# Decay differences in row tiles of two banks, Silus in pairs, and the state-space phase's first weights fetched a phase earlier

## The chip, the cores and the metric

The kernel runs on one core of a Trainium2 chip. The metric is the device time of one execution in microseconds. A core has TensorE (PE, matmuls into PSUM), VectorE (DVE), ScalarE (ACT, activations by loaded tables), GpSimd (POOL) and SyncE (SP, here the queue that issues most DMAs). Each has its own instruction stream; they wait for one another on semaphores only.

## The reference

A network of two layers on x of 4 x 512 tokens with 256 features. The part that the change touches is layer 0, a Mamba-2 block gated by a feed-forward network:

```
xn = layernorm(x)
gate, x', B, C, dt = split(xn @ in_proj_w)
x', B, C = silu(conv1d(x', B, C) + conv_b);  dt = softplus(dt + dt_bias)
cum = cumsum(dt * -exp(A_log)) within a chunk
Y_diag[i] = sum over j <= i of (C_i . B_j) * exp(cum_i - cum_j) * dt_j * x'_j
Y_off[i]  = (C_i . state before the chunk) * exp(cum_i)
hidden = (Y_diag + Y_off + D * x') * silu(gate)
s = (hidden * rsqrt(mean(hidden^2)) * norm_w) @ out_proj_w
x = x + s * silu(ffn(xn))
```

There are 64 heads of 64 features with a state of 128. The kernel uses chunks of 128 tokens, which gives the same result. Layer 1, attention and a mixture of experts, follows and isn't touched. All is fp32; most matmuls are made of three fp32r products of a high and a low part.

## The kernel before

The program runs phase after phase, with a barrier between two: `front_phase` (0 to 197 us), `ssm_phase` (197 to 1239 us), `mamba_output_phase`, `layernorm_phase`, the router, attention and the experts.

`front_phase` has 32 steps, one for each of 4 batches and 8 tiles of the hidden dimension. In step n TensorE computes `hidden(n)` (12 fp32r matmuls of 512 columns into `pg` and `pu`) and `down(n - 2)` (12 of 256 columns into `po`). ScalarE and VectorE make `h`, `h_hi` and `h_lo` from these (`silu`, `gated`, `hidden_high`, `hidden_low`). Other work is set into steps by tables: `SPLIT_AT` splits weights, `TURN_AT` transposes the normalised tokens, `DT_AT` and `CONV_AT` project dt, B and C, `FIELD_AT` turns dt-derived tables. Two steps after its projection (`n - 2 in CONV_AT`), `turn_b` transposes B and multiplies it with C, for which it waits for ScalarE's `b_t` and `c_t`. `statistics` for batches 1 to 3 stands in step 0 on VectorE, `scales` and ScalarE's `deviation` in step 1.

`ssm_phase` treats 128 units, each a pair of heads (128 features) and a batch of 512 tokens: 16 duos of two pairs, 8 units each, even units for the first pair of a duo and odd ones for the second. `pipeline` lists for each engine the stages of a slot with their lags: `(y_diag, 3)` in slot j treats unit j - 3. The order of this list is the order in the engine's stream. The stages of a unit:

- `project_x`, `project_gate` (TensorE, 6 matmuls of 512 columns each, into the banks `px` and `pg`)
- `conv_first` (ScalarE) and `conv_taps` (VectorE, three instructions) on `px`, then `conv_silu` (ScalarE) to `xs`; `gate` (ScalarE, Silu) to `sg`
- `decay_difference` for heads e = 0, 1: `own` (the stationary operand, minus or plus one and the rows of cum) times `other` gives cum_i - cum_j with signs into the bank `pd`; SyncE's `cum_rows` fetches these rows. For e = 0 a matmul of `pick` and `later` adds a large negative number where j > i; for e = 1 ScalarE clamps by Relu. Then `decay` (Exp, in place) and `scores` (VectorE, times `cb_m`) to `m_t`. Both heads use the one bank, the second after the first's `scores`
- `transposes` (TensorE, `xs` into the bank `pt`), `x_times_dt` (VectorE) to `xdt`, `x_to_state` (GpSimd) to `xw`
- `y_diag` (TensorE, `xdt` and `m_t` into the bank `pyd`, each head in one half of the partitions), `direct_term` (VectorE) to `t2`
- `states`, `first_state`, `recurrence`, `y_off`, `off_term` (TensorE, ScalarE and VectorE, by the bank `ps`)
- `add_terms`, `gated`, `h_low`, `add_squares` (GpSimd); `h_high`, `squares` (ScalarE)
- `project_out` (TensorE, 12 matmuls of 256 columns into the two banks of `po`), `add_out` (VectorE, after odd units)

The eight banks of PSUM are `px`, `pg`, `pt`, `pyd`, `ps`, `pd` and the two of `po`. Exp and Silu lie in different tables of ScalarE; the stream of a slot has Exp, Exp, Silu, Silu, so two table loads. Weights of a duo are fetched by `weights` and split by `split_high` (ScalarE) and `split_low` (VectorE) in units 0 and 1, for the first duo inside this phase.

The orders of the three engines are:

```
pipeline(pe, (project_x, 0), (difference_first, 2), (y_off, 4), (project_gate, 0), (states, 3), (transposes, 2), (difference_second, 2), (project_out, 6), (y_diag, 3))
pipeline(act, (decay_first, 2), (split_high, -1), (out_weights_high, 0), (conv_first, 0), (squares, 6), (h_high, 5), (first_state, 3), (decay_second, 2), (gate, 0), (conv_silu, 1))
pipeline(dve, (off_term, 4), (scores_first, 2), (split_low, -1), (out_weights_low, 0), (conv_taps, 0), (recurrence, 3), (scores_second, 2), (add_out, 6), (x_times_dt, 2), (direct_term, 3))
```

## Time and profile before

| | |
|---|---|
| median of 3 runs | 1875.09 us (1874.92 to 1875.89) |
| profiled execution | 1872.85 us |
| its span, first to last instruction | 1870.9 us |
| mean granted clock of TensorE | 0.946 of full |
| busy in the span: TensorE, VectorE, ScalarE, GpSimd | 88%, 74%, 75%, 50% |
| state-space phase , steady part in stretches of 100 us (400 to 1200 us): TensorE, VectorE, ScalarE, GpSimd | 100%, 88 to 91%, 95 to 96%, 70 to 72% |

Spans and rows come from one profiled execution, with times from the span's start. A row of a timeline gives start, duration, engine, line, operation, output and inputs, shapes and count; in brackets stands the idle time of the engine before it, with what ended it. Rows of like instructions in succession are merged, and the duration is then from the first start to the last end. Ends of matmuls are modelled, and overlap the next start; the step from start to start is the measure. A matmul of full fp32 operands shows as two instructions. The granted clock is 1.0 where TensorE runs at its upper level of 2.4 GHz.

### The profile page before, as it was taken

What the parts mean: (1) busy time and instruction counts of PE and PEld (TensorE: products, weight loads), DVE (VectorE), ACT (ScalarE), POOL (GpSimd) and SP (SyncE); (2) the same over time, 40 slices, a digit from 0 to 9 for tenths busy, and PEclk for the clock granted to TensorE, in tenths of its full rate; (3) what the DMA queues carried; (4) which work ended last, traced back from release to release, by engine and by line L of the source; (5) the groups of instructions that cost most, each with busy time, mean ns of one, the idle gap of its engine ahead of it and who ended that gap; (6) DMA issues with size and microseconds to landing.
All of it is one profiled execution on the core that took longest, in us unless ns stands there. A gap on an engine that the chain in (4) does not pass through costs nothing. (4 is left out here: it accounts for less than half of the span.)

```text
span 1870.9 us, 40963 instructions
## 1 busy us (share of the span) xinstructions
...
## 2 busy tenths in 40 slices
...
DMA packets 155555, 148.28 MB, mean 79 GB/s; under 512 B 53191, under 2 KB 137934, under 8 KB 155346
## 3 DMA queue, kind: packets, MB, share of 16 engines
...
q14 instruction: 43, 0.35, 0.1%
...
## 5 line engine op out<-in xcount | busy, mean ns | idle before, releaser
L1009 DVE SCALAR_TENSOR_TENSOR ssm_y<-ssm_px,ssm_prm,ssm_y 128x511 f32<-128x511 f32 (+2 forms) x384 | 286.5, 746 | 14.9 <-ACT ssm_y L930 5.9
L1117 POOL TENSOR_TENSOR ssm_h_lo<-ssm_t,ssm_h_hi 128x512 fp32r<-128x512 f32 x128 | 165.7, 1295 | 96.7 <-ACT ssm_h_hi L976 96.7
L1105 POOL TENSOR_TENSOR ssm_t<-ssm_t 128x384 f32<-128x384 f32 x128 | 129.7, 1013 | 130.7 <-DVE ssm_t L1063 130.7
L1027 DVE SCALAR_TENSOR_TENSOR ssm_m_t<-ssm_pd,cb_m 128x512 f32<-128x512 f32 x256 | 175.1, 684 | 12.5 <-ACT ssm_pd L950 11.3
L1587 ACT ACTIVATE at_pe_<-at_sc,at_nm 128x128 f32<-128x128 f32 (+3 forms) x256 | 136.3, 546 | 49.2 <-DVE at_nm L1669 45.7
L950 ACT ACT_TABLE_LOAD x128 | 164.2, 1283 | 2.3
L1123 POOL TENSOR_TENSOR sq_acc<-sq_acc,ssm_sq 128x512 f32<-128x512 f32 x128 | 165.8, 1295 | 0.1
L1111 POOL TENSOR_TENSOR ssm_t<-ssm_t,ssm_sg 128x512 f32<-128x512 f32 x128 | 164.2, 1283 | 0.1
L937 ACT ACT_TABLE_LOAD x126 | 161.7, 1283 | 2.2
L950 ACT ACTIVATE ssm_pd<-ssm_pd 128x512 f32<-128x512 f32 x256 | 149.0, 582 | 8.0 <-PE ssm_pd L852 2.5
L1663 DVE TENSOR_REDUCE at_mx<-at_sc 128x1 f32<-128x128 f32 (+3 forms) x256 | 124.6, 487 | 37.4 <-PE at_sc L1472 35.6
L1096 POOL TENSOR_TENSOR ssm_xw<-ssm_xdt,ssm_tab 128x384 f32<-128x384 f32 x128 | 106.5, 832 | 85.8 <-DVE ssm_xdt L1018 85.8
L54 PE MATMUL ssm_po<-ssm_wo_hi,ssm_h_hi 128*128 128x256 f32 x512 | 142.7, 279 | 3.6 <-POOL ssm_h_lo L1117 3.6
L55 PE MATMUL ssm_po<-ssm_wo_lo,ssm_h_hi 128*128 128x256 f32 x512 | 142.4, 278 | 0.0
L56 PE MATMUL ssm_po<-ssm_wo_hi,ssm_h_lo 128*128 128x256 f32 x512 | 142.4, 278 | 0.0
L876 PE MATMUL ssm_pyd<-ssm_m_t,ssm_xdt 128*64 128x128 f32 x2048 | 140.1, 279 | 0.0
L1063 DVE TENSOR_TENSOR ssm_t<-ssm_ps,ssm_er 128x384 f32<-128x384 f32 x128 | 71.2, 557 | 93.4 <-PE ssm_ps L895 93.1
L54 PE MATMUL ssm_px<-xt_hi,ssm_w_hi 128*128 128x512 f32 x256 | 115.1, 450 | 21.8 <-DVE ssm_w_lo L992 16.4
L1053 DVE SCALAR_TENSOR_TENSOR ssm_S<-ssm_S,ssm_tab,ssm_ps 128x64 f32<-128x64 f32 x512 | 119.7, 275 | 7.0 <-ACT ssm_S L962 2.5
...
L876 PEld LDWEIGHTS ssm_pyd<-ssm_m_t,ssm_xdt 128*64 128x64 f32 x2048 | 109.2, 136 | 17.2 <-issue 0.7
L1483 PE MATMUL at_tp<-ident,at_pe_ 128*128 128x128 f32 x640 | 114.3, 277 | 4.3 <-ACT at_pt_ L1596 1.1
...
## 6 DMA issues: line engine op xcount, KB each, us to landing
ssm_er<-ecum SPq DMA_DIRECT2D x256, 96.0 KB, 2.7
...
```

Source lines behind the costliest of these rows:

```text
L54: pe.matmul(out, w_hi[k], x_hi[k], start=(k == 0 and not seeded), stop=False, skip_group_check=part)
L55: pe.matmul(out, w_hi[k], x_lo[k], start=False, stop=False, skip_group_check=part)
L56: last = pe.matmul(out, w_lo[k], x_hi[k], start=False, stop=(k == n - 1 and not more), skip_group_check=part)
L876: last = pe.matmul(pyd[e * HD:(e + 1) * HD, t], xdt[:, j % R, c * P + e * HD:c * P + (e + 1) * HD], m_t[:, j % R, e, t], start=True, stop= ...
L937: act.activation(sg[:, j, :], pg[:, :], ACT.Silu).then_inc(gate_done, 1)
L950: act.activation(pd[:, :], pd[:, :], ACT.Exp, scale=(1.0, -1.0)[e]).then_inc(exp_done, 1)
L1009: dve.scalar_tensor_tensor(y[:, j % 2, i:SEQ], px[:, 0:SEQ - i], prm[:, j, 3 - i:4 - i], y[:, j % 2, i:SEQ], ALU.mult, ALU.add).then_inc(t ...
L1027: dve.scalar_tensor_tensor(m_t[:, j % R, e, :], pd[:, :], 1.0, cb_m[:, c:c + CPB, :].rearrange("p c i -> p (c i)"), ALU.min, ALU.mult)\
L1111: pool.tensor_tensor(h[:, j % R, :], t2[:, j % R, :], sg[:, j, :], ALU.mult).then_inc(h_ready, 1)
L1117: pool.tensor_tensor(h_lo[:, j % 2, :], h[:, j % R, :], h_hi[:, j % 2, :].bitcast(F32), ALU.subtract)\
L1123: pool.tensor_tensor(sq_acc[:, j // 2, :], sq_acc[:, j // 2, :], sq[:, j % 2, :], ALU.add).then_inc(acc_done, 1)
L1587: act.activation(pe_[:, u % 4, 0:n], sc[u % 4][:, 0:n], ACT.Exp, bias=nm[:, i, h:h + 1], accum_out=rs[:, i, h:h + 1]).then_inc(exp_done, 1)
```

## The change

It has five parts.

1. `w_xg` of the first duo goes to buffers `first_raw`, `first_hi`, `first_lo` that outlive the front phase. The front phase fetches them after its own weights, and splits them in step 26 (ScalarE) and step 28 (VectorE). `ssm_phase` uses these buffers for its weights; its waits and splits for the first duo are gone.
2. In the front phase `TURN_AT` is a step later, `statistics` stands in step 1, `scales` and `deviation` in step 2, `turn_b`, `take_b` and `take_cb` three steps after the projection, and the second `turn_field` in step 22 for 21.
3. Both heads' differences are computed with the sign cum_j - cum_i, clamped by one Relu and taken to Exp with scale -1. `pd` has two banks. Head e has its rows at the partitions 32 e to 32 e + 9 of `own` and `other`, so that each matmul reads 10 partitions; the matmul of `later` and `pick` is gone. GpSimd sets up `other`; VectorE sets up `own` alone. The rows are fetched by four transfers a unit for two. Relu, Exp and `scores` each treat 1,024 columns, and `scores` is a product without the minimum.
4. `transposes` and `y_diag` share the bank `pty`: `y_diag` of unit n waits for `xdt` of unit n + 1, and `transposes` for `t2` of unit n - 2.
5. The orders of the engines' stages are new. ScalarE treats `conv_silu` of two units and `gate` of two units in even slots.

```diff
@@ front_phase
-        TURN_AT = {2: (2, 3), 3: (4, 5), 4: (6, 7)}
+        TURN_AT = {3: (2, 3), 4: (4, 5), 5: (6, 7)}
-        FIELD_AT = {17: 0, 21: 1}
+        FIELD_AT = {17: 0, 22: 1}
...
+            sp.wait_ge(w_lo_done, DYN + KT)
+            sp.dma_start(first_raw[:, :], w_xg[0:2].rearrange("e p n -> p e n")).then_inc(first_in, 16)
             sp.wait_ge(scal["last"], 1)
...
-                if n - 2 in CONV_AT:
-                    turn_b(CONV_AT[n - 2])
+                if n - 3 in CONV_AT:
+                    turn_b(CONV_AT[n - 3])
...
+                if n == 26:
+                    first_high()
...
+                if n == 28:
+                    first_low()
...
-                if n == 0:
+                if n == 1:
                     statistics(1, 1, BATCH)
@@ ssm_phase
-        px, pg, pt, pyd, ps, pd = (pb(n) for n in ("px", "pg", "pt", "pyd", "ps", "pd"))
-        po = pb("po", CPB * DM)
+        px, pg, pty, ps = (pb(n) for n in ("px", "pg", "pty", "ps"))
+        pd, po = pb("pd", (2, SEQ)), pb("po", (CPB * DM,))
...
-                if j < 2:
-                    pe.wait_ge(w_ready, 2 * k + j + 1)
+                if j < 2 and not first(k):
+                    pe.wait_ge(w_ready, 2 * k + j - 1)
...
-                wait(pe, m_ready, 2 * (n - 1) + e)
-                if e == 0:
-                    pe.matmul(pd[:, :], pick[:, :], later[:, :, :].rearrange("p c t -> p (c t)"), start=True, stop=False)
-                pe.matmul(pd[:, :], own[:, r, e, :], other[:, r, e, :], start=(e == 1), stop=True).then_inc(d_ready, 1)
+                wait(pe, m_ready, n - 1)
+                for e in range(2):
+                    rows = slice(RG * e, RG * e + 2 + 2 * CPB)
+                    last = pe.matmul(pd[:, e, :], own[rows, r, :], other[rows, r, :, :].rearrange("s c t -> s (c t)"),
+                                     start=True, stop=True)
+                last.then_inc(d_ready, 1)
...
 def transposes
-                wait(pe, xdt_ready, n - 1)
+                wait(pe, t2_done, n - 2)
...
 def y_diag
-                pe.wait_ge(m_ready, 2 * n)
-                pe.wait_ge(xdt_ready, n)
+                pe.wait_ge(m_ready, n)
+                if isinstance(k, int) and N(k, j) == PAIRS * BATCH:
+                    pe.wait_ge(xdt_ready, n)
+                else:
+                    pe.wait_ge(xdt_ready, n + 1)
                 wait(pe, t2_done, n - 1)
...
-                if e == 1:
-                    act.activation(pd[:, :], pd[:, :], ACT.Relu).then_inc(relu_done, 1)
-                    act.wait_ge(relu_done, N(k, j))
-                act.activation(pd[:, :], pd[:, :], ACT.Exp, scale=(1.0, -1.0)[e]).then_inc(exp_done, 1)
+            def clamp(k, j):
+                act.wait_ge(d_ready, N(k, j))
+                act.activation(pd[:, :, :], pd[:, :, :], ACT.Relu).then_inc(relu_done, 1)
+
+            def decay(k, j):
+                act.wait_ge(relu_done, N(k, j))
+                act.activation(pd[:, :, :], pd[:, :, :], ACT.Exp, scale=-1.0).then_inc(exp_done, 1)
...
-                dve.scalar_tensor_tensor(m_t[:, j % R, e, :], pd[:, :], 1.0,
-                                         cb_m[:, c:c + CPB, :].rearrange("p c i -> p (c i)"), ALU.min, ALU.mult)\
-                   .then_inc(m_ready, 1)
+                dve.tensor_tensor(m_t[:, j % R, :, :], pd[:, :, :],
+                                  cb_m[:, c:c + CPB, :].rearrange("p c i -> p (c i)").unsqueeze(1).broadcast_to([P, 2, SEQ]),
+                                  ALU.mult).then_inc(m_ready, 1)
...
+            pipeline(pe, (project_x, 0), (y_off, 4), (project_gate, 0), (differences, 2), (states, 3), (transposes, 2),
+                     (project_out, 6), (y_diag, 3))
...
+            pipeline(act, (out_weights_high, 0), (even(conv_silu), 2), (odd(gate), 1), (split_high, -1), (conv_first, 0), (odd(conv_silu), 1),
+                     (squares, 5), (h_high, 5), (even(gate), 0), (clamp, 2), (first_state, 3), (decay, 2))
...
+            pipeline(dve, (split_low, -1), (off_term, 4), (out_weights_low, 0), (conv_taps, 0), (x_times_dt, 2), (recurrence, 3), (odd(add_out), 6),
+                     (direct_term, 3), (scores, 2))
...
+            pipeline(pool, (x_to_state, 3), (add_squares, 7), (gated, 5), (add_terms, 4), (h_low, 5))
```

How the instructions then stand is shown for the three engines that the prediction speaks of, each in the steady part of the state-space phase. First TensorE, from the end of `project_x` to the start of `project_out` (rows of `project_gate` are left out); `ssm_pd` are the differences, `ssm_ps` with `c_t` is `y_off` and with `b_tok` `states`, and the transposes read `ident`. Before:

```order
L851 MATMUL ssm_pd<-ssm_later,ssm_pick 128x512
L852 MATMUL ssm_pd<-ssm_other,ssm_own 128x512
L895 MATMUL ssm_ps<-c_t,ssm_S 128x128 x3
L54 MATMUL ssm_pg<-xt_hi,ssm_w_hi 128x512
...
L886 MATMUL ssm_ps<-ssm_xw,b_tok 128x128 x3
L865 MATMUL ssm_pt<-ident,ssm_xs 128x128 x4
L852 MATMUL ssm_pd<-ssm_other,ssm_own 128x512
L54 MATMUL ssm_po<-ssm_wo_hi,ssm_h_hi 128x256
```

And now, with 4 rows of `project_gate` left out:

```order
L917 MATMUL ssm_ps<-c_t,ssm_S 128x128 x3
L54 MATMUL ssm_pg<-xt_hi,first_hi 128x512
...
L56 MATMUL ssm_pg<-xt_hi,first_lo 128x512
L875 MATMUL ssm_pd<-ssm_other,ssm_own 128x512 x2
L908 MATMUL ssm_ps<-ssm_xw,b_tok 128x128 x3
L884 MATMUL ssm_pty<-ident,ssm_xs 128x128 x4
L54 MATMUL ssm_po<-ssm_wo_hi,ssm_h_hi 128x256
```

Here the weights of `project_gate` are read from `first_hi` and `first_lo`. The matmul of `later` is gone, the two differences stand together ahead of `states`, and nothing stands any more between the transposes and `project_out`.

ScalarE, before, one slot from a table load to the same one of the next slot; `ssm_y` is `conv_first`, `ssm_xs` `conv_silu`, `ssm_sg` `gate`, and `ssm_pd` Relu or Exp:

```order
L950 ACT_TABLE_LOAD
L950 ACTIVATE ssm_pd<-ssm_pd 128x512
L930 ACTIVATE ssm_y<-ssm_px,ssm_prm 128x512
L982 ACTIVATE ssm_sq<-ssm_t 128x512
L976 ACTIVATE ssm_h_hi<-ssm_t 128x512
L962 ACTIVATE ssm_S<-ssm_ps 128x128
L948 ACTIVATE ssm_pd<-ssm_pd 128x512
L950 ACTIVATE ssm_pd<-ssm_pd 128x512
L937 ACT_TABLE_LOAD
L937 ACTIVATE ssm_sg<-ssm_pg 128x512
L943 ACTIVATE ssm_xs<-ssm_y 128x512
L950 ACT_TABLE_LOAD
```

And now, an even slot, up to its exponent:

```order
L963 ACT_TABLE_LOAD
L963 ACTIVATE ssm_xs<-ssm_y 128x512
L957 ACTIVATE ssm_sg<-ssm_pg 128x512
L950 ACTIVATE ssm_y<-ssm_px,ssm_prm 128x512
L963 ACTIVATE ssm_xs<-ssm_y 128x512
L997 ACTIVATE ssm_sq<-ssm_t 128x512
L991 ACTIVATE ssm_h_hi<-ssm_t 128x512
L957 ACTIVATE ssm_sg<-ssm_pg 128x512
L967 ACTIVATE ssm_pd<-ssm_pd 128x1024
L977 ACTIVATE ssm_S<-ssm_ps 128x128
L971 ACT_TABLE_LOAD
L971 ACTIVATE ssm_pd<-ssm_pd 128x1024
```

In the odd slot behind it are `conv_first`, `squares`, `h_high`, Relu, `first_state` and Exp, with no table load.

VectorE, before, one slot with `add_out` (`out_acc`) from `off_term` (`ssm_t<-ssm_ps`) on; `ssm_m_t` are the scores, `ssm_y` the taps, `ssm_xdt` is `x_times_dt` and `ssm_t<-ssm_xs` `direct_term`:

```order
L1063 TENSOR_TENSOR ssm_t<-ssm_ps,ssm_er 128x384
L1027 SCALAR_TENSOR_TENSOR ssm_m_t<-ssm_pd,cb_m 128x512
L1009 SCALAR_TENSOR_TENSOR ssm_y<-ssm_px,ssm_prm,ssm_y 128x511
L1009 SCALAR_TENSOR_TENSOR ssm_y<-ssm_px,ssm_prm,ssm_y 128x510
L1009 SCALAR_TENSOR_TENSOR ssm_y<-ssm_px,ssm_prm,ssm_y 128x509
L1053 SCALAR_TENSOR_TENSOR ssm_S<-ssm_S,ssm_tab,ssm_ps 128x64 x4
L1027 SCALAR_TENSOR_TENSOR ssm_m_t<-ssm_pd,cb_m 128x512
L1073 TENSOR_TENSOR out_acc<-ssm_po,out_acc 128x1024
L1018 TENSOR_TENSOR ssm_xdt<-ssm_pt,ssm_tab 128x512
L1042 SCALAR_TENSOR_TENSOR ssm_t<-ssm_xs,ssm_prm,ssm_pyd 128x512
```

And now:

```order
L1072 TENSOR_TENSOR ssm_t<-ssm_ps,ssm_er 128x384
L1024 SCALAR_TENSOR_TENSOR ssm_y<-ssm_px,ssm_prm,ssm_y 128x511
L1024 SCALAR_TENSOR_TENSOR ssm_y<-ssm_px,ssm_prm,ssm_y 128x510
L1024 SCALAR_TENSOR_TENSOR ssm_y<-ssm_px,ssm_prm,ssm_y 128x509
L1033 TENSOR_TENSOR ssm_xdt<-ssm_pty,ssm_tab 128x512
L1062 SCALAR_TENSOR_TENSOR ssm_S<-ssm_S,ssm_tab,ssm_ps 128x64 x4
L1080 TENSOR_TENSOR out_acc<-ssm_po,out_acc 128x1024
L1051 SCALAR_TENSOR_TENSOR ssm_t<-ssm_xs,ssm_prm,ssm_pty 128x512
L1042 TENSOR_TENSOR ssm_m_t<-ssm_pd,cb_m 128x1024
```

`x_times_dt` has moved ahead of `recurrence` but stands behind the three taps, and the one `scores` ends the slot.

## Rows read from the trace of the kernel before

**Rows 1.** Windows view, one 100 us stretch: busy us of each engine, instructions, clock.
```profile
500.00:600.00 100.00, 100.00 (x749) 87.64 (x746) 90.17 (x166) 96.59 (x148) 70.89 (x64) 1.00 0.18 45
```

**Rows 2.** Timeline of TensorE, one slot: start us, us, engine, line, operation, count.
```profile
303.76 0.50 PE L54 MATMUL ssm_px<-xt_hi,ssm_w_hi 128*128 128x512 f32 x1
...
305.26 0.40 PE L851 MATMUL ssm_pd<-ssm_later,ssm_pick 128*128 128x512 f32 x1
305.49 0.39 PE L852 MATMUL ssm_pd<-ssm_other,ssm_own 128*128 128x512 f32 x1
305.73 0.83 PE L895 MATMUL ssm_ps<-c_t,ssm_S 128*128 128x128 f32 x6
306.31 0.48 PE L54 MATMUL ssm_pg<-xt_hi,ssm_w_hi 128*128 128x512 f32 x1
...
308.81 0.48 PE L852 MATMUL ssm_pd<-ssm_other,ssm_own 128*128 128x512 f32 x1
...
310.31 0.28 PE L55 MATMUL ssm_po<-ssm_wo_lo,ssm_h_hi 128*128 128x256 f32 x1
310.43 0.28 PE L56 MATMUL ssm_po<-ssm_wo_hi,ssm_h_lo 128*128 128x256 f32 x1
310.64 1.09 PE L876 MATMUL ssm_pyd<-ssm_m_t,ssm_xdt 128*64 128x128 f32 x16
311.66 0.50 PE L54 MATMUL ssm_px<-xt_hi,ssm_w_hi 128*128 128x512 f32 x1
312.00 0.39 PE L55 MATMUL ssm_px<-xt_lo,ssm_w_hi 128*128 128x512 f32 x1
```

**Rows 3.** Timeline of TensorE, start of the last slot that projects.
```profile
1201.41 0.50 PE L54 MATMUL ssm_px<-xt_hi,ssm_w_hi 128*128 128x512 f32 x1
```

**Rows 4.** Timeline of ScalarE, the same slot.
```profile
305.13 1.28 ACT L950 ACT_TABLE_LOAD   x1
306.43 0.58 ACT L950 ACTIVATE ssm_pd<-ssm_pd 128x512 f32<-128x512 f32 x1
...
309.33 0.58 ACT L948 ACTIVATE ssm_pd<-ssm_pd 128x512 f32<-128x512 f32 x1 [0.39 <-PE ssm_pd L852]
```

**Rows 5.** Timeline of ScalarE, an activation of 1,024 columns from PSUM.
```profile
192.25 1.02 ACT L472 ACTIVATE ffn_og<-ffn_po 128x1024 f32<-128x1024 f32 x1 [2.95 <-PE ffn_po L56]
```

**Rows 6.** Timeline of VectorE, the same slot.
```profile
303.72 0.68 DVE L1018 TENSOR_TENSOR ssm_xdt<-ssm_pt,ssm_tab 128x512 f32<-128x512 f32 x1
...
307.07 0.68 DVE L1027 SCALAR_TENSOR_TENSOR ssm_m_t<-ssm_pd,cb_m 128x512 f32<-128x512 f32 x1
307.73 2.32 DVE L1009 SCALAR_TENSOR_TENSOR ssm_y<-ssm_px,ssm_prm,ssm_y 128x511 f32<-128x511 f32 x3
...
311.45 1.21 DVE L1073 TENSOR_TENSOR out_acc<-ssm_po,out_acc 128x1024 f32<-128x1024 f32 x1
```

**Rows 7.** Timeline, start of the state-space phase; brackets give idle time and releaser.
```profile
197.54 0.53 POOL L1125 MEMSET ssm_flags<- 128x512 f32 x1 [194.27 <-POOLq L44]
...
201.49 6.44 DVE L1085 TENSOR_SCALAR ssm_other<-ssm_flags 128x512 fp32r<-128x512 f32 x4 [2.18 <-POOL ssm_flags L1133]
...
208.58 0.79 PE L54 MATMUL ssm_px<-xt_hi,ssm_w_hi 128*128 128x512 f32 x1 [16.36 <-DVE ssm_w_lo L992]
```

**Rows 8.** Timeline of TensorE, its longer waits in the front phase.
```profile
26.91 1.97 PE L344 MATMUL ffn_side<-ident,ffn_x 128*128 128x128 f32 x8 [3.11 <-DVE ffn_x L594]
...
81.53 0.66 PE L402 MATMUL ffn_side<-ident,ffn_b_t 128*128 128x128 f32 x4 [2.61 <-ACT c_t L494]
...
107.13 0.66 PE L402 MATMUL ffn_side<-ident,ffn_b_t 128*128 128x128 f32 x4 [4.33 <-ACT c_t L494]
```

**Rows 9.** Timeline of ScalarE, first convolution step of the third and the seventh unit.
```profile
223.34 0.77 ACT L930 ACTIVATE ssm_y<-ssm_px,ssm_prm 128x512 f32<-128x512 f32 x1
...
252.90 0.77 ACT L930 ACTIVATE ssm_y<-ssm_px,ssm_prm 128x512 f32<-128x512 f32 x1
```

170 lines of the change are left out of this document (75 added, 95 removed).

## The prediction

> **What bounds the kernel now.** I read the windows view first. In the state-space phase TensorE is busy for all of a 100 us stretch at the full granted clock, ScalarE for 96.59 us of it and VectorE for 90.17 [rows 1]. A busy share of matmuls is modelled, so I then read the timeline of one slot, to see whether matmuls follow one another at their own pace. They do: from the first projection at 303.76 to the next slot's at 311.66 no engine is waited for, and the two 0.23 us steps 305.26, 305.49, 305.73 are what a 512-column matmul takes [rows 2]. The slot of that timeline is 7.90 us. The mean slot is (1201.41 - 303.76) / 114 = 7.87 us [rows 2, 3], 114 being the slots between these two. So TensorE sets the steady pace, and ScalarE, though nearly full, only sets it where TensorE has less to do: while the pipeline fills and drains. Outside the loop I looked for waits of TensorE. The largest here is the 16.36 us ahead of the first projection at 208.58 [rows 7]; in the front phase there are 3.11, 2.61 and 4.33 us [rows 8].
>
> **Part 1, the phase's first weights come ready.** Before, TensorE starts at 208.58, though the first engines of the phase run at 197.54 [rows 7]. In between the weights are fetched and split, and VectorE makes the four copies of `other` from 201.49 for 6.44 us ahead of its part of the split. The change fetches and splits them in the front phase, and the first `project` has no wait left. TensorE can start some 0.15 us after 197.54: 208.58 - 197.69 = 10.9 us. What the front phase pays is one activation of 1,024 columns, 1.02 us by [rows 5], and one VectorE instruction, 1.21 us by [rows 6]. Both engines idle longer than that in each of its last steps (ScalarE waits 2.95 us ahead of the row in [rows 5]), and TensorE reads their product two steps later: nothing. What is late next is the cumulative rows. GpSimd now makes five flag steps and two copies, by its 0.53 us row [rows 7] and an estimate of 0.7 to 1.3 us for each other one some 6 us, so to about 203.5; three slots later, after 209, TensorE wants them. Covered. Term: **-11**, bounds -11 and -6 (if GpSimd's copies or the four transfers take 5 us more).
>
> **Part 2, the front phase's order.** The statistics of the later tiles move from step 0 to step 1, their turns from steps 2 to 4 to steps 3 to 5, and `turn_b` and its evictions from two steps after the projection to three. TensorE's 2.61 us wait for `c_t` goes whole: by then a further step of matmuls lies between (12 of 0.23 and 12 of 0.12 us by the spacings of [rows 2], 4.2 us). The 4.33 us one becomes a shorter wait in `down`, since VectorE is still behind with the softplus: about 1.5 us stay. The 3.11 us one becomes about 2: the statistics start a step later than before, the turn too. That is 2.6 + 2.8 + 1.1 = 6.5; VectorE and ScalarE must keep up from there and give back about 1.5. Term: **-5**, bounds -8 and 0.
>
> **Part 3, the steady slot on TensorE.** Three things change in it.
> The matmul of `later` and `pick` goes: -0.23 us [rows 2], with nothing in its place, since clamping with Relu on both heads makes the mask needless.
> The two difference matmuls stand next to each other, read 10 partitions each (from 0 and from 32) instead of 128 and write two banks. A row of that form isn't in the trace. The nearest is `y_diag`, whose 128x64 tiles lie in two halves of the array: its 16 instructions have 15 spacings in 1.09 - 0.28 = 0.81 us, 0.054 each, where full-width ones (6 in 0.83, so 0.11) take twice that for as many columns [rows 2]. So tiles side by side do run at once. I take the second matmul as starting 0.07 us after the first and not 0.23: -0.16; bounds -0.23 and 0.
> The array's tiling must be changed on the way in and out. Again `y_diag` shows it: the last product before it is followed after 0.21 us where 0.12 is usual (310.31 to 310.43 to 310.64), +0.09; from its start to the second projection matmul at 312.00 are 1.36 us, of which 16 x 0.054 + 0.23 = 1.10 are work, +0.26 [rows 2]. Together 0.35, some of it the tail of the last pair; I take +0.30, bounds 0 and 0.35.
> The Trainium skill, "TensorEngine Tiling", Key Properties under Tiling Modes, says that changing the tiling mode, not merely the tile, drains TensorE, and that different tiles may compute in parallel. The trace agrees on both, by the 0.35 us and the 0.054 us above. By the drain alone the slot would gain 0.23 and lose 0.35, which is rival (b) below; by the parallel tiles alone it would gain 0.39.
>
> **Part 4, the other engines in the steady slot.** ScalarE: one of two table loads a slot goes, -1.28 [rows 4]; two exponents and a Relu of 512 columns (0.58 each) become an exponent and a Relu of 1,024, about 1.0 each [rows 4, 5], +0.3. But the work is now uneven: an even slot holds four Silus and both loads, some 8.4 us, an odd one 3.9. By laying them along TensorE's slot, the even one starts 1.1 us early and ends 0.4 us late, and the odd one takes that up. VectorE: two `scores` of 0.68 become one of about 1.2 [rows 6]; without `add_out` it has 6.0 us a slot and with it 7.1, and the splits of weights add 0.26 on average, so it fits in 7.8.
> The new order adds two close waits. `y_diag` now waits for `x_times_dt` of the *next* unit, since both use the bank `pty`. In my layout the turns end at 5.45 us of the slot, VectorE then needs 0.68, so 6.1, and TensorE comes to `y_diag` at 6.7: 0.6 us to spare. Queued behind it on TensorE is the whole next slot. In the slots where VectorE splits weights its taps (2.32 us) end a microsecond later and 0.2 us is lost; where ScalarE splits the output weights first, an odd gate is 0.3 us late for the next projection. Per eight slots 0.4 us: **+0.05** a slot, bounds 0 and +0.15.
> SyncE issues 8 transfers a slot for 6; it waits most of a slot anyway, and the rows are fetched two slots ahead. Nothing.
> Sum for a slot: -0.23 - 0.16 + 0.30 + 0.05 = -0.04, over the 122 full slots **-5**; bounds from the terms: -0.46 x 122 = -56 and +0.27 x 122 = +33.
>
> **Part 5, filling and draining.** Between the convolution steps of the third and the seventh unit lie 29.56 us, 7.4 a slot [rows 9], although `project_out` isn't there yet and TensorE has 6 us of work: ScalarE sets this pace. It is 1 us lighter now, but the loop difference, Relu, exponent, scores, next difference is still there with a load in every other slot. I lay it out at 6.6 a slot: -0.8 x 4 = -3. The draining slots with exponents are two: **-1**. Bounds for both: -7 and 0.
>
> **The sum.** -11 - 5 - 5 - 3 - 1 = -25. The profiled execution took 1872.85 us (span 1870.9, 1.95 around it): 1848. The median of the three runs is 2.2 above it, so the forecast for the median is **1850 us**.
>
> **Rivals.**
> (a) The tile change is cheap. For it: part of the 0.26 us behind `y_diag` may be its own last pair, and full-precision matmuls of 128 columns follow here, not the projection. Against it: the 0.09 in front has no such excuse. With 0.10 instead of 0.30 the slot gains 0.24: -29 - 20 = -49, **1826**. Where there is neither overlap nor change the slot gains 0.18 and the time is 1833.
> (b) The pair doesn't overlap and both changes cost in full: -0.23 + 0.35 + 0.05 = +0.17, +21 us, against -20 elsewhere: **1876**, no change. With half of the overlap it is 1866. For it: no row shows tiles of rows overlapping, only tiles of columns.
> (c) Slower: the shared bank `pty`. Turn, `x_times_dt` and `y_diag` now form a chain through VectorE within one slot, and VectorE comes to `x_times_dt` only after `off_term` and the 2.32 us of taps. It decides as soon as VectorE starts the taps more than 0.9 us later than I have it (3.0 us into the slot), which is when `scores` of the slot before ends past 3.3. Then the lateness feeds itself, as VectorE's own waits for TensorE move along. At 0.5 us a slot it is +61 - 25 = +36, **1911**. Against it: VectorE's 6.9 us of mean work.
> (d) The early start isn't worth 11 us, as the third slot waits for the rows: +5, **1855**, within the forecast's range.
>
> **How the numbers follow.** The forecast with (d) 0.50 (1838 to 1863), (a) 0.25, (b) 0.17, of which half lies below 1871, (c) 0.08. A measurement of this kernel tells 0.2% from nothing, 3.75 us. Slower than 1878.8: (c) and a little of (b), 0.10. Within: the middle of (b), 0.07. Faster 0.83. The range that leaves 2 in 10 out reaches down to (a), 1824, and up into (b), 1870.
>
> **What would show it.** First projection of the phase at about 192.7 us and not 208.58. In the slot: 0.07 or 0.23 us between the two rows of L875; a space before and behind them; the wait of `ssm_pty` at the diagonal product for VectorE, which should be under 0.1 us a slot on average. The mean slot should be 7.83; above 7.95 (b) holds, above 8.1 (c), under 7.7 (a). ScalarE's table loads fall by half, and idle time appears on it. What would make me wrong most cheaply is the 0.30 us: each 0.1 us of it is 12 us of the time.

## The result and the profile after

| | before | after |
|---|---|---|
| median | 1875.01 us (1874.03 to 1875.89, 4 runs) | 1860.82 us (1856.42 to 1862.06, 4 runs) |
| ratio | | 0.992, 95% interval 0.990 to 0.994 |
| profiled execution, its span | 1872.85, 1870.9 | 1862.06, 1860.4 |
| busy in the span: TensorE, VectorE, ScalarE, GpSimd | 88%, 74%, 75%, 50% | 89%, 74%, 69%, 50% |
| first `project_x` of the state-space phase | 208.58 | 189.95 |
| seventh `project_x` | 248.38 | 229.32 |
| last `project_x` | 1201.41 | 1186.01 |
| start of the next phase | 1240.50 | 1226.88 |

The change gains 14 us. Read from place to place, the difference is: -18.6 before the first projection, -0.4 over the six slots in which the pipeline fills, **+3.7** over the 121 slots from the seventh projection to the last, +1.8 over the drain. That is -13.6 at the end of the state-space phase. The phases behind it aren't touched and took 630.4 us before and 633.5 after; over the fourteen profiles of this study they lie between 627.9 and 638.8 in no order, so I leave that part out. So the gain stands ahead of the loop, and the loop, which the change is mostly about, loses.

The windows view, the stretch of [rows 1] (busy us of TensorE, its weight loads, VectorE, ScalarE and GpSimd, with the number of instructions):

```profile
500.00:600.00 100.00, 99.73 (x737) 82.28 (x737) 87.94 (x153) 82.48 (x121) 70.39 (x64) 1.00 0.16 41
```

TensorE is still busy all the time, with 12 instructions less in 100 us; ScalarE has fallen from 96.59 to 82.48 us and VectorE from 90.17 to 87.94. The timeline of TensorE in one slot, which answers to [rows 2], and the view of line 875 (shortest, median and longest duration in ns):

```profile
506.27 0.50 PE L54 MATMUL ssm_px<-xt_hi,first_hi 128*128 128x512 f32 x1
...
509.60 0.40 PE L56 MATMUL ssm_pg<-xt_hi,first_lo 128*128 128x512 f32 x1
509.93 0.50 PE L875 MATMUL ssm_pd<-ssm_other,ssm_own 10*128 10x512 f32 x2
510.36 0.94 PE L908 MATMUL ssm_ps<-ssm_xw,b_tok 128*128 128x128 f32 x6
511.13 0.60 PE L884 MATMUL ssm_pty<-ident,ssm_xs 128*128 128x128 f32 x4
...
513.07 1.09 PE L898 MATMUL ssm_pty<-ssm_m_t,ssm_xdt 128*64 128x128 f32 x16
514.10 0.50 PE L54 MATMUL ssm_px<-xt_hi,first_hi 128*128 128x512 f32 x1
```

```profile
L875 PE MATMUL ssm_pd<-ssm_other,ssm_own x256: 467/495/498, 205.5 to 1202.5; 10*128 10x512 f32 x128
```

This slot takes 514.10 - 506.27 = 7.83 us. The two differences show in one row of 0.50 us, and each of them lasts 0.495: they start together, 3 to 4 ns apart by their start times in all 128 pairs, so they overlap in full. The change of tiling shows in the steps of 0.33 ahead of them (509.60 to 509.93; 0.23 is usual), of 0.43 behind them (509.93 to 510.36; again 0.23 is usual) and of 0.77 for the six of `states` (0.67 where all is full height). Seven of the eight slots of a duo are like this. The eighth, slot 6, takes 8.43 us, in each of the 16 duos. Timelines of ScalarE, TensorE and VectorE in one slot 6:

```profile
291.68 0.91 ACT L984 ACTIVATE ssm_wo_hi<-ssm_wo_raw 128x256 fp32r<-128x256 f32 x2 [0.67 <-PE ssm_po L56]
292.61 1.28 ACT L963 ACT_TABLE_LOAD   x1
...
292.54 0.50 PE L54 MATMUL ssm_px<-xt_hi,first_hi 128*128 128x512 f32 x1
...
295.07 0.50 PE L54 MATMUL ssm_pg<-xt_hi,first_hi 128*128 128x512 f32 x1 [0.21 <-ACT ssm_sg L957]
...
299.94 1.09 PE L898 MATMUL ssm_pty<-ssm_m_t,ssm_xdt 128*64 128x128 f32 x16
300.96 0.50 PE L54 MATMUL ssm_px<-xt_hi,first_hi 128*128 128x512 f32 x1
...
296.94 2.30 DVE L1024 SCALAR_TENSOR_TENSOR ssm_y<-ssm_px,ssm_prm,ssm_y 128x511 f32<-128x511 f32 x3
299.16 0.68 DVE L1033 TENSOR_TENSOR ssm_xdt<-ssm_pty,ssm_tab 128x512 f32<-128x512 f32 x1
```

ScalarE splits the output weights first in this slot (L984). It waits 0.67 us for `project_out` of the slot before, which still reads the old ones, and the table load, the odd `conv_silu` and the odd gate come late; `project_gate` waits 0.21 us for that gate. Further on `x_times_dt` starts at 299.16, 6.6 us after `project_x` where 5.5 is usual, and the diagonal product behind it at 299.94.

The start of the phase, GpSimd and TensorE:

```profile
189.91 0.53 POOL L1122 MEMSET ssm_flags<- 128x512 f32 x1 [186.65 <-POOLq L44]
...
193.61 1.17 POOL L1131 CAST ssm_other<-ssm_flags 128x512 fp32r<-128x512 f32 x2
...
189.95 0.77 PE L54 MATMUL ssm_px<-xt_hi,first_hi 128*128 128x512 f32 x1 [5.40 <-PEq L44]
```

The 16.36 us of [rows 7] are 5.40, and nothing but the barrier is waited for.

### The profile page after: what moved, and what is told of

Same layout as the page of the kernel before. It is cut to its first block and busy times, and to the rows that moved or that the text cites. A ratio compares the mean times of both kernels' runs of the same rounds, so it can differ in the third digit from the quotient of the medians.

```text
span 1860.4 us, 40348 instructions
## 1 busy us (share of the span) xinstructions
PE 1648.2 (89%) x11431; PEld 1333.3 (72%) x11431; DVE 1369.4 (74%) x2953; ACT 1277.1 (69%) x2399; POOL 931.1 (50%) x935
## 5 line engine op out<-in xcount | busy, mean ns | idle before, releaser
L950 ACT ACTIVATE ssm_y<-ssm_px,ssm_prm 128x512 f32<-128x512 f32 x128 | 99.5, 777 | 129.8 <-PE ssm_px L56 129.8
L1120 POOL TENSOR_TENSOR sq_acc<-sq_acc,ssm_sq 128x512 f32<-128x512 f32 x128 | 164.1, 1282 | 0.1
L967 ACT ACTIVATE ssm_pd<-ssm_pd 128x1024 f32<-128x1024 f32 x128 | 129.8, 1014 | 43.4 <-PE ssm_pd L875 43.4
L54 PE MATMUL ssm_po<-ssm_wo_hi,ssm_h_hi 128*128 128x256 f32 x512 | 154.4, 302 | 4.9 <-POOL ssm_h_lo L1114 4.9
L1042 DVE TENSOR_TENSOR ssm_m_t<-ssm_pd,cb_m 128x1024 f32<-128x1024 f32 x128 | 155.9, 1218 | 2.1 <-ACT ssm_pd L971 2.1
L898 PE MATMUL ssm_pty<-ssm_m_t,ssm_xdt 128*64 128x128 f32 x2048 | 140.1, 279 | 4.0 <-issue 2.0
L971 ACT ACTIVATE ssm_pd<-ssm_pd 128x1024 f32<-128x1024 f32 x128 | 130.7, 1021 | 0.7
L1051 DVE SCALAR_TENSOR_TENSOR ssm_t<-ssm_xs,ssm_prm,ssm_pty 128x512 f32<-128x512 f32 x128 | 95.1, 743 | 43.6 <-PE ssm_pty L898 43.6
L898 PEld LDWEIGHTS ssm_pty<-ssm_m_t,ssm_xdt 128*64 128x64 f32 x2048 | 109.7, 136 | 22.0 <-issue 7.4
L54 PE MATMUL ssm_px<-xt_hi,first_hi 128*128 128x512 f32 x256 | 115.0, 449 | 8.5 <-PEq L44 5.4
L908 PE MATMUL ssm_ps<-ssm_xw,b_tok 128*128 128x128 f32 x768 | 119.6, 292 | 1.8 <-DVE ssm_t L1072 1.8
```

Of the source, the lines that this page charges most:

```text
L54: pe.matmul(out, w_hi[k], x_hi[k], start=(k == 0 and not seeded), stop=False, skip_group_check=part)
L898: last = pe.matmul(pty[e * HD:(e + 1) * HD, t], xdt[:, j % R, c * P + e * HD:c * P + (e + 1) * HD], m_t[:, j % R, e, t], start=True, stop= ...
L971: act.activation(pd[:, :, :], pd[:, :, :], ACT.Exp, scale=-1.0).then_inc(exp_done, 1)
L1042: dve.tensor_tensor(m_t[:, j % R, :, :], pd[:, :, :], cb_m[:, c:c + CPB, :].rearrange("p c i -> p (c i)").unsqueeze(1).broadcast_to([P, 2, ...
L1120: pool.tensor_tensor(sq_acc[:, j // 2, :], sq_acc[:, j // 2, :], sq[:, j % 2, :], ALU.add).then_inc(acc_done, 1)
```

## The experiments

Each kernel is the changed one or the one before with the edit that its heading names. "First", "seventh" and "end" are the first and seventh `project_x` and the start of the next phase in the profile; slots are from start to start of `project_x`. The kernel before was timed again beside the experiments, with medians of 1875.5 to 1877.7 us, and each ratio is to the runs beside it.

| | median, us | ratio to before, interval | first | seventh | usual slot | slot 6 | end |
|---|---|---|---|---|---|---|---|
| before | | | 208.58 | 248.38 | 7.87 | 7.89 | 1240.5 |
| after | 1860.8 | 0.992, 0.990 to 0.994 | 189.95 | 229.32 | 7.83 | 8.43 | 1226.9 |
| e1 | 1860.7 | 0.991, 0.989 to 0.993 | 190.41 | 232.32 | 7.83 | 8.42 | 1231.3 |
| e2 | 1852.8 | 0.986, 0.984 to 0.989 | 190.51 | 232.41 | 7.83 | 7.82 | 1219.5 |
| e11 | 1851.2 | 0.987, 0.985 to 0.989 | 189.60 | 227.41 | 7.83 | 7.83 | 1214.7 |
| e3 | 1840.9 | 0.981, 0.979 to 0.983 | 189.26 | 226.75 | 7.67 | 8.42 | 1209.0 |
| e4 | 1887.1 | 1.006, 1.004 to 1.008 | 189.48 | 227.96 | 8.05 | 8.52 | 1252.7 |
| e5 | 1829.1 | 0.975, 0.973 to 0.977 | 188.95 | 226.45 | 7.67 | 7.67 | 1195.3 |
| e6 | 1826.1 | 0.973, 0.972 to 0.975 | 189.35 | 226.84 | 7.67 | 7.67 | 1193.0 |
| e12 | 1828.4 | 0.974, 0.973 to 0.976 | 189.14 | 226.65 | 7.67 | 7.67 | 1193.0 |
| e7 | 1871.0 | 0.998, 0.996 to 0.999 | 199.33 | 245.27 | 7.87 | 7.89 | 1238.6 |
| e8 | 1868.0 | 0.995, 0.993 to 0.997 | 200.77 | 239.03 | 7.87 | 7.89 | 1230.9 |
| e9 | 1865.0 | 0.993, 0.991 to 0.995 | 197.57 | 237.28 | 7.88 | 7.88 | 1229.4 |
| e10 | 1856.1 | 0.990, 0.987 to 0.994 | 189.09 | 227.27 | 7.88 | 7.88 | 1219.2 |

### e1: ScalarE's split of the output weights behind the odd gate

```diff
-            pipeline(act, (out_weights_high, 0), (even(conv_silu), 2), (odd(gate), 1), (split_high, -1), ...
+            pipeline(act, (even(conv_silu), 2), (odd(gate), 1), (out_weights_high, 0), (split_high, -1), ...
```

> The changed kernel with one edit: ScalarE treats out_weights_high behind the two conv_silu/gate stages of slot 6 instead of ahead of them. In the changed kernel's trace slot 6 of each duo takes 8.43 us from project_x to project_x where the others take 7.83. Theory A, two things end together: ScalarE waits for project_out and the odd gate is late (0.45 us of the 0.60), but VectorE's own chain (scores of slot 5 end at 294.7, off_term 0.48, out_weights_low 1.56, taps 2.22, x_times_dt to 299.84) ends just as late without it, 7.30 us after project_x at 292.54. Then this edit alone gives nothing: slot 6 stays at 8.3 to 8.45, the wait before project_gate goes (0.21 to under 0.05), and the wait of the diagonal product grows by 0.4. Time 1859 to 1861. Theory B, ScalarE alone is the cause: slot 6 falls to 7.98 or below, 7 us less, 1853.

Slot 6 stayed at 8.42. The same slot 6 on ScalarE, TensorE and VectorE:

```profile
296.34 0.90 ACT L984 ACTIVATE ssm_wo_hi<-ssm_wo_raw 128x256 fp32r<-128x256 f32 x2
...
295.54 0.50 PE L54 MATMUL ssm_px<-xt_hi,first_hi 128*128 128x512 f32 x1
...
297.62 0.48 PE L54 MATMUL ssm_pg<-xt_hi,first_hi 128*128 128x512 f32 x1
...
302.94 1.09 PE L898 MATMUL ssm_pty<-ssm_m_t,ssm_xdt 128*64 128x128 f32 x16 [0.53 <-issue]
...
302.15 0.68 DVE L1033 TENSOR_TENSOR ssm_xdt<-ssm_pty,ssm_tab 128x512 f32<-128x512 f32 x1
```

ScalarE is on time and `project_gate` waits for nothing, but the diagonal product starts 7.40 us after `project_x`, as in the changed kernel, now behind a wait of 0.53. Theory A holds: two late chains end together, and mending one shows nothing. (The fill of this execution, to the seventh projection, took 2.5 us more than the changed kernel's: TensorE's granted clock was 0.58 and 0.57 from 212 to 220 us, where it was 1.00 in the changed kernel.)

### e2 and e11: both chains of slot 6, in two ways

e2 treats the output weights in halves, and has e1's order of ScalarE; e11 only moves the two stages in the orders:

```diff
@@ e2, ScalarE: one half in unit slot 5, one in 6; project_out waits for its own
-                if j == 6:
+                if j in (5, 6):
+                    e = j - 5
...
-                    wait(act, out_done, UNITS * k)
+                    wait(act, out_done, UNITS * k - 1 + e)
@@ e2, VectorE
-            ... (out_weights_low, 0), (conv_taps, 0), (x_times_dt, 2), (recurrence, 3), ...
+            ... (out_low_even, 0), (conv_taps, 0), (x_times_dt, 2), (recurrence, 3), (out_low_odd, 0), ...
@@ e11, VectorE, with e1's order of ScalarE
-            pipeline(dve, (split_low, -1), (off_term, 4), (out_weights_low, 0), (conv_taps, 0), ...
+            pipeline(dve, (split_low, -1), (out_weights_low, 0), (off_term, 4), (conv_taps, 0), ...
```

> The changed kernel, with the output weights of a duo split in two halves: ScalarE makes the first head pair's high part in slot 5, where project_out of unit 6 is done and ScalarE idles ahead of conv_first, and the second's in slot 6 behind the odd gate; VectorE makes the first low part ahead of the taps of slot 6 (0.8 us for 1.6), the second behind recurrence; project_out of units 0 and 1 each wait for their own half. Theory A: both of the late chains of slot 6 go, slot 6 falls from 8.43 to 7.83 to 7.9, mean of a duo from 7.903 to 7.83 to 7.84; 121 slots give 8 to 9.6 us: 1851 to 1853. Rival: the slot of 8.43 comes from the chain through the shared bank pty, which VectorE enters late after any additional work in slots 5 to 7; then the loss only moves to slot 5 or 7 and the mean stays above 7.87, time above 1857.

> The first experiment (ScalarE's out_weights_high behind the odd gate; slot 6 stayed at 8.42) with one more move: VectorE treats out_weights_low ahead of off_term instead of behind it, the two halves still together. In the changed kernel's trace the first half takes 0.48 us from 295.38, the second 1.25 us from 295.77, while GpSimd's add_terms runs from 295.54 to 296.73; in the kernel with the halves apart each of all 32 takes 0.48, and none starts while add_terms runs. Theory: the second half is held up by GpSimd (both read and write SBUF only), some 0.77 us, and add_terms can only start behind off_term. Ahead of off_term GpSimd is idle, both halves take 0.48 (0.39 steps), VectorE comes to x_times_dt 6.3 us after project_x at the latest, and slot 6 falls from 8.42 to 7.83; all 32 instructions at 0.48. Time 1851 to 1853. Rival: two in a row take 1.6 us for a reason of their own (the row of 257 elements, the second's operands); then slot 6 is 8.1 to 8.2 and the time 1857.

Both give 7.82 to 7.83 in slot 6 and about 1852 us: the whole loss of slot 6 is mended, and stays away from slots 5 and 7 (7.82 to 7.83 too). Why `out_weights_low` had cost VectorE 1.56 us for two short instructions is seen in the changed kernel, on VectorE and GpSimd, each read in a stretch that keeps rows apart:

```profile
295.38 0.48 DVE L1014 SCALAR_TENSOR_TENSOR ssm_wo_lo<-ssm_wo_raw,ssm_wo_hi 128x256 fp32r<-128x256 f32 x1
...
295.77 1.25 DVE L1014 SCALAR_TENSOR_TENSOR ssm_wo_lo<-ssm_wo_raw,ssm_wo_hi 128x256 fp32r<-128x256 f32 x1
...
295.54 1.19 POOL L1102 TENSOR_TENSOR ssm_t<-ssm_t 128x384 f32<-128x384 f32 x1 [1.25 <-DVE ssm_t L1072]
```

The first half takes 0.48 us, the second 1.25, ending 0.29 us after GpSimd's `add_terms`. Of all 32 such instructions (the view of one line: count, then shortest, median and longest in ns), in the changed kernel and in e11:

```profile
L1014 DVE SCALAR_TENSOR_TENSOR ssm_wo_lo<-ssm_wo_raw,ssm_wo_hi x32: 474/858/1248, 232.2 to 1180.8; 128x256 fp32r<-128x256 f32 x32
```

```profile
L1014 DVE SCALAR_TENSOR_TENSOR ssm_wo_lo<-ssm_wo_raw,ssm_wo_hi x32: 474/477/481, 229.3 to 1169.1; 128x256 fp32r<-128x256 f32 x32
```

Ahead of `off_term` GpSimd has nothing to do, and none is held. The Trainium skill, "SBUF — State Buffer", under "SBUF: two separate sides", says that VectorE and GpSimd share a pair of ports as an exclusive lock, which an instruction of VectorE with two SBUF inputs takes against one of GpSimd that reads SBUF, as `add_terms` does: the rows agree, 0.48 against 1.25 us.

### e3 and e4: the tiles of the differences

e3 lets both matmuls read 128 partitions, with `own` zero outside of each head's ten rows; e4 keeps ten partitions, but the same ten for both heads:

```diff
@@ e3
-        own = sb("own", [P, 2, P], F32R)
+        own = sb("own", [P, 2, 2, P], F32R)
...
-                    rows = slice(RG * e, RG * e + 2 + 2 * CPB)
-                    last = pe.matmul(pd[:, e, :], own[rows, r, :], other[rows, r, :, :].rearrange("s c t -> s (c t)"),
+                    last = pe.matmul(pd[:, e, :], own[:, r, e, :], other[:, r, :, :].rearrange("s c t -> s (c t)"),
@@ e4
+                    rows = slice(0, 2 + 2 * CPB)
+                    last = pe.matmul(pd[:, e, :], own[rows, r, e, :], other[rows, r, e, :, :].rearrange("s c t -> s (c t)"),
```

> The changed kernel, with each head's stationary operand own zero-filled over all 128 partitions, so that the two difference matmuls read 128 partitions and not 10; same rows, same two banks, same order. This takes away the two changes of tiling and the overlap of the pair. Theory A (the forecast's terms): the second starts 0.23 us after the first instead of 0.10 (+0.13), and the 0.30 of tile changes go (-0.30): slot 7.83 to 7.66, and with slot 6 still long, 121 slots give -16 to -20 us: 1841 to 1845. Rival B: the tile changes cost nothing and the steady slot is held at 7.83 by another engine (the chain through pty): slot 7.83 to 7.96, time 1860 to 1877.

> The changed kernel, with both heads' rows at partitions 0 to 9 (own and other kept apart per head), so that the two difference matmuls read the same 10 partitions, still in tiles, and cannot run side by side; the tile changes stay. Theory A: the second starts 0.23 us after the first instead of 0.10, all else alike: +0.13 a slot, 7.96, and 121 slots give +16 us: 1877. Against the full-height run this gives the tile changes alone, 0.30 a slot. Rival B: the two rows don't overlap in the changed kernel either, and the 0.10 between them is only how records are stamped: no change, 7.83 and 1861.

TensorE and its weight loads (PEld) in e3, then TensorE in e4, both from the last matmul of `project_gate` to the transposes (the last row of e4 is the second of its pair, read by itself):

```profile
509.90 0.39 PE L56 MATMUL ssm_pg<-xt_hi,first_lo 128*128 128x512 f32 x1
510.13 0.63 PE L875 MATMUL ssm_pd<-ssm_other,ssm_own 128*128 128x512 f32 x2
510.60 0.83 PE L908 MATMUL ssm_ps<-ssm_xw,b_tok 128*128 128x128 f32 x6
511.26 0.60 PE L884 MATMUL ssm_pty<-ident,ssm_xs 128*128 128x128 f32 x4
...
509.91 0.42 PEld L875 LDWEIGHTS ssm_pd<-ssm_other,ssm_own 128*128 128x128 f32 x2
```

```profile
507.36 0.40 PE L56 MATMUL ssm_pg<-xt_hi,first_lo 128*128 128x512 f32 x1
507.68 0.72 PE L875 MATMUL ssm_pd<-ssm_other,ssm_own 10*128 10x512 f32 x2
508.33 0.94 PE L908 MATMUL ssm_ps<-ssm_xw,b_tok 128*128 128x128 f32 x6
509.11 0.60 PE L884 MATMUL ssm_pty<-ident,ssm_xs 128*128 128x128 f32 x4
...
508.02 0.38 PE L875 MATMUL ssm_pd<-ssm_other,ssm_own 10*128 10x512 f32 x1
```

And the weight loads of the pair in the changed kernel:

```profile
509.92 0.18 PEld L875 LDWEIGHTS ssm_pd<-ssm_other,ssm_own 10*128 10x128 f32 x2 [0.36 <-issue]
```

The steps from start to start, in us, from the three traces (rounded one by one):

| | gate's last to pair | first to second of the pair | second to `states` | `states` to transposes | sum |
|---|---|---|---|---|---|
| full height (e3) | 0.23 | 0.23 | 0.23 | 0.67 | 1.36 |
| two tiles (after) | 0.33 | 0.00 | 0.43 | 0.77 | 1.53 |
| one tile twice (e4) | 0.33 | 0.34 | 0.31 | 0.77 | 1.75 |

The sums differ as the slots do (7.67, 7.83, 8.05). Going into tiles costs 0.10, going out 0.19, and `states` takes 0.11 more: together **0.40**. The pair starts at once and not 0.23 apart, which saves all of that **0.23**. So e3's slot came out as expected to 0.01 us and its rival falls, but its two terms didn't: I had 0.30 and 0.13, by a reading of 0.10 us between the starts of the pair, and only their difference of 0.17 was right. That is also why e4 missed, at +0.22 a slot for an expected +0.13. Its second matmul on the same ten rows starts 0.34 after the first, not 0.23, and what follows the pair comes 0.12 sooner than behind the overlapping one; why, no run shows. Its rival, that the pair doesn't overlap in the changed kernel, falls with the 26 us that e4 took more. Where the weight loads stand is seen too: at full height the load starts at 509.91, 0.22 ahead of its matmul, in tiles at 509.92 for a matmul at 509.93.

### e5, e6 and e12: together, and the drain

e5 is e2 and e3 in one. e6 adds the two orders below. e12 is e11, e3 and these orders.

```diff
-            pipeline(act, ... (squares, 5), (h_high, 5), (even(gate), 0), ...
+            pipeline(act, ... (h_high, 5), (squares, 5), (even(gate), 0), ...
-            pipeline(pool, (x_to_state, 3), (add_squares, 7), (gated, 5), (add_terms, 4), (h_low, 5))
+            pipeline(pool, (x_to_state, 3), (gated, 5), (add_squares, 7), (add_terms, 4), (h_low, 5))
```

> The changed kernel with both edits at once: output weights in two halves, and the two difference matmuls over 128 partitions. Theory: they add up, since slot 6 was held by VectorE's chain (8.42 us in both the changed kernel and the full-height one) and the other slots by TensorE. Slot 6 then has out_weights_low's first half ahead of the taps: x_times_dt ends about 6.6 us after project_x, TensorE comes to the diagonal product at 6.65, so slot 6 7.67 to 7.75, the others 7.67. 15 slots of 0.7 less than the full-height run's 1840.9: 1829 to 1832. Rival: VectorE is now too full (7.2 us of work in an odd slot and 0.9 for a split) to fit 7.67, and the lateness through the shared bank gives slots of 7.8 and more: 1837 or above.

> As the run before it, and in two orders: GpSimd treats gated ahead of add_squares and ScalarE h_high ahead of squares, as the kernel before does. In the drain of the changed kernel TensorE waits 1.60 and 3.33 us for h_low in its last two project_out; ahead of h_low stand add_squares (1.24 step) and squares (0.52 step) that it doesn't need. Theory: the drain from the last project_x to the next phase falls from 40.8 by 1.2 to 1.8 us for each of the last one or two slots, 2 us in all; the steady slots stay at 7.67, as GpSimd idles 30% there. Rival: the drain's length comes from TensorE's lower clock in the last project_out (steps of 0.16 for 0.12 us) or from sq_acc's last sums, and nothing is gained.

> As the run before it, with the difference matmuls over 128 partitions and the drain's two orders (gated ahead of add_squares, h_high ahead of squares). Theory: slot 6 and all others at 7.67, as in the form with the halves apart, by moves in the orders alone; time 1824 to 1828. Rival: with slots of 7.67 VectorE reaches x_times_dt too late in slot 6, which then stays at 7.8 or more: 1829 and above.

e5 has 7.67 in every slot, and TensorE waits for nothing between 230 and 1146 us. In e5 the last projection to the next phase takes 1195.27 - 1154.12 = 41.15 us, in e6 1193.01 - 1154.51 = 38.50: the two orders are worth **2.65**. The last `project_out` in the changed kernel (what led to it on GpSimd and ScalarE ahead of it), and in e6:

```profile
1216.57 1.30 POOL L1120 TENSOR_TENSOR sq_acc<-sq_acc,ssm_sq 128x512 f32<-128x512 f32 x1
1217.83 1.27 POOL L1108 TENSOR_TENSOR ssm_t<-ssm_t,ssm_sg 128x512 f32<-128x512 f32 x1
1220.36 1.26 POOL L1114 TENSOR_TENSOR ssm_h_lo<-ssm_t,ssm_h_hi 128x512 fp32r<-128x512 f32 x1 [1.26 <-ACT ssm_h_hi L991]
...
1219.13 0.63 ACT L997 ACTIVATE ssm_sq<-ssm_t 128x512 f32<-128x512 f32 x1 [3.86 <-POOL ssm_t L1108]
1219.67 0.61 ACT L991 ACTIVATE ssm_h_hi<-ssm_t 128x512 fp32r<-128x512 f32 x1
...
1221.67 0.42 PE L54 MATMUL ssm_po<-ssm_wo_hi,ssm_h_hi 128*128 128x256 f32 x1 [3.33 <-POOL ssm_h_lo L1114]
```

```profile
1188.65 0.38 PE L54 MATMUL ssm_po<-ssm_wo_hi,ssm_h_hi 128*128 128x256 f32 x1 [2.07 <-POOL ssm_h_lo L1121]
```

In the changed kernel `add_squares` (L1120) and `squares` (L997) stand ahead of `gated` and `h_high`, which the last product waits for. e12, with full height as in e6, gives the time of e6 with the output weights moved in the orders alone; between 1826.1 and 1828.4 the runs don't tell.

### e7 to e10: the start of the phase, on the kernel before

e7 is part 1 alone, without its move of `other` to GpSimd; e9 has that too; e8 is part 2 alone; e10 is e9 and e8.

```diff
@@ e7, to the kernel before
+                act.activation(first_hi_w[:, :], first_raw[:, :], ACT.Copy).then_inc(first_hi, 1)
...
+                dve.tensor_tensor(first_lo_w[:, :], first_raw[:, :], first_hi_w[:, :].bitcast(F32), ALU.subtract)\
@@ e9, to e7
-                    dve.tensor_scalar(other[:, r, e, :], flags[:, :, :].rearrange("p c t -> p (c t)"), (1.0, -1.0)[e], None,
+                    pool.tensor_scalar(other[:, r, e, :], flags[:, :, :].rearrange("p c t -> p (c t)"), (1.0, -1.0)[e], None,
```

> The kernel before, with only part 1 of the change: the first duo's weights fetched and split in the front phase. Theory (the forecast's -11): project_x starts 10.9 us earlier, at 197.7 instead of 208.58; the third slot may then wait for VectorE's four copies of other (till about 208 us), which stay in this kernel: 0 to 3 us given back. Steady slots 7.87. Time 9 to 11 below the kernel before. Rival: the split in steps 26 and 28 delays the front phase, and less than 6 us are left of the gain.

> The preload run before it (part 1 alone: 1871 us, first project_x 9.3 us earlier but only 3 us left by the seventh), with the four copies of other made by GpSimd instead of VectorE, as the changed kernel does with its two. In the preload run VectorE's copies took 203.23 to 209.59 and its first taps started right behind them, while their input was ready since about 203; TensorE's second project_x waited 7.16 us for these taps. Theory: that was what ate the gain; with the copies on GpSimd (about 1.3 us each, behind 203.2) VectorE's taps start at about 203, the second slot takes 6.2 us and not 12.6, and by the seventh project_x 9 to 11 us are left against the kernel before: 1864 to 1867. Rival: the third slot then waits for the rows that come behind GpSimd's copies (till about 209, and a transfer of 2 us), and 4 us or more of it are lost again.

VectorE and TensorE in e7, then VectorE and GpSimd in e9:

```profile
203.23 6.44 DVE L1104 TENSOR_SCALAR ssm_other<-ssm_flags 128x512 fp32r<-128x512 f32 x4 [2.18 <-POOL ssm_flags L1152]
209.59 2.30 DVE L1028 SCALAR_TENSOR_TENSOR ssm_y<-ssm_px,ssm_prm,ssm_y 128x511 f32<-128x511 f32 x3
...
211.95 0.80 PE L54 MATMUL ssm_px<-xt_hi,first_hi 128*128 128x512 f32 x1 [7.16 <-DVE ssm_y L1028]
```

```profile
201.31 2.32 DVE L1029 SCALAR_TENSOR_TENSOR ssm_y<-ssm_px,ssm_prm,ssm_y 128x511 f32<-128x511 f32 x3 [2.02 <-ACT ssm_y L950]
...
201.53 5.89 POOL L1154 TENSOR_SCALAR ssm_other<-ssm_flags 128x512 fp32r<-128x512 f32 x4
```

In e7 the first projection is 9.25 us earlier, but the seventh only 3.1: VectorE's copies of `other` (6.44 us) stand ahead of the first taps. I had allowed 0 to 3 for that, and it took 6.1. (The front phase of this execution ended 1.8 us later than in the kernel before; in e9, which has the same front phase, it ended as before, so this isn't the change's doing.) With the copies on GpSimd (e9) first and seventh are 11.0 and 11.1 earlier. So the early weights alone keep 3.1 us at the seventh projection, and with the move of the copies all 11. What the move gives alone wasn't run. In the kernel before, ScalarE and VectorE split the first weights like this:

```profile
201.27 1.15 ACT L923 ACTIVATE ssm_w_hi<-ssm_w_raw 128x512 fp32r<-128x512 f32 x2 [7.99 <-DMA ssm_w_raw<-in_w_xg]
...
207.85 1.28 DVE L992 TENSOR_TENSOR ssm_w_lo<-ssm_w_raw,ssm_w_hi 128x512 fp32r<-128x512 f32 x2
```

The first high part is ready at about 202, and its low part, some 0.7 us of work, waits for the copies until 207.85. By these rows the move alone could bring the first projection forward by some 6 us, which is an estimate.

> The kernel before, with only part 2 of the change: statistics, scales, deviation and the turns a step later, turn_b and its evictions three steps after their projection. The changed kernel's front ends about 7.7 us earlier, of which the forecast had -5. Theory: all of it is from this order: project_x of the first unit at 200.9, 7 to 8 us earlier than 208.58, and the rest of the kernel as before: 7 to 8 us less. Rival: part of the 7.7 is TensorE's clock in this stretch, or the preloading's (its transfers and buffers move other ones); then less than 5 here.

> The kernel before with parts 1 and 2 of the change: first weights in the front phase, copies of other on GpSimd, and the front phase's new order; the steady loop stays as before. Theory: the two add up: first project_x at 190 (-18.6), seventh at 230 to 231 (-17 to -19), steady slots 7.87, time 1856 to 1858; then the changed kernel as a whole, 1861, loses 2 to 5 us in its steady part against this one, while the full-height form with halves gains 27. Rival: the two share a cause (TensorE's clock in the front phase) and give 14 or less together, 1861 or more.

e8's first projection is 7.8 us earlier. Its waits ahead of the three places of [rows 8] are 1.67 and 0.35, 0, and 2.39 us, 5.6 less than before. The other 2.2, by difference, go with TensorE's clock: in the kernel before it was granted 0.50 from 28 to 32 us, behind the first of these waits, and 0.62 and 0.57 in e7 and e9, whose front phase has the same order; in e8, e10 and the changed kernel it was 1.00. e10 is 19.5 earlier at the first and 21.1 at the seventh projection and takes 1856.1 us. It has the old loop and drain, and its next phase starts 7.7 us before the changed kernel's. Its median is 5 us lower, but single runs of the two overlap (1853.5 to 1859.8, 1856.4 to 1862.1).

## Why the prediction was right, and where it wasn't

The forecast of 1850 with its range held, and the sign; but it lay 11 us low, two terms were off by more than they are large, and inside part 3 two errors nearly cancel. That the time fell into the range is in part luck.

- **Part 1, -11.** Measured -10.96 (16.36 to 5.40). Right, and (d) falls: GpSimd's flags and copies ended at 194.8, 4.9 us after the start, where I had 6. I didn't see that the gain hung on VectorE being free (e7, e9).
- **Part 2, -5.** Measured -7.7 in the changed kernel. The three waits gave 5.6 (e8) where my working had 6.5 less 1.5 given back; the rest goes with the clock, which I had not counted.
- **Part 3, the slot on TensorE.** Forecast -0.23 - 0.16 + 0.30 = -0.09, measured 7.83 against 7.88 on the mean: -0.05, which over 121 slots is -5.9 us for -10.9. Term by term: the matmul of `later` -0.21 (e3 against before); the overlap -0.23 and not -0.16, since the pair starts together and not 0.07 apart, which was the end of my bounds; the tile changes +0.40 and not +0.30, above my bound of 0.35. The last two were off by 0.07 and 0.10 in opposite ways, so their sum was right to 0.03 and neither of them was. Rival (a) falls, as the change isn't cheap. Of (b) the missing overlap falls, but its dearer change of tiling was nearer than mine. And the edit to tiles costs 0.16 a slot against full height in seven slots of eight, 16.8 us over the loop; I didn't put that form beside it.
- **Part 4, +0.05 a slot.** Here it is the mechanism that failed. I had 0.4 us in eight slots, from 0.3 for the odd gate behind the output weights and 0.2 a time where VectorE splits weights, which is 0.5 even if it occurs once. The second didn't occur: those slots take 7.83. The first was named rightly, but slot 6 lost 0.60: on ScalarE I had not counted the wait for `project_out` (0.67), and on VectorE I had not laid out slot 6 at all, where `out_weights_low` pushes the taps by 1.56 us and so the chain of rival (c), taps, `x_times_dt`, diagonal product. (c) as priced is wrong, but its mechanism holds in one slot of eight. In 16 slots 6 that is +9.6 us, where I had +6. With part 3 it gives the +3.7 for the -5 that I had; the mean slot is 7.91 and not 7.83.
- **Part 5, fill -3.** Measured -0.4; in the changed kernel the clock was granted 0.50 from 202 to 204 us. With the clock full from 194 us on (e11) the six slots took 37.8 us, -2.0 against [rows 9]'s execution and -0.4 against e8 (38.3). I laid the slots out at 6.6 by the loop of the exponents. They took 7.3, since without `project_out` between them turns, `x_times_dt` and the diagonal product follow one another. TensorE, then VectorE:

```profile
219.55 0.60 PE L884 MATMUL ssm_pty<-ident,ssm_xs 128*128 128x128 f32 x4
220.98 1.09 PE L898 MATMUL ssm_pty<-ssm_m_t,ssm_xdt 128*64 128x128 f32 x16 [0.83 <-issue]
...
220.19 0.69 DVE L1033 TENSOR_TENSOR ssm_xdt<-ssm_pty,ssm_tab 128x512 f32<-128x512 f32 x1 [0.35 <-PE ssm_pty L884]
```

- **Part 5, drain -1.** Measured +1.8. I had not costed the new order of GpSimd and of ScalarE's `squares`; it costs 2.65 (e6). Without it, -0.9.

The sum of the misses at the end of the phase: -2.6 ahead of it, +2.6 fill, +8.7 loop, +2.8 drain: +11.4 before rounding, which turns the forecast -25 into the -13.6 measured.
